# Moved weight loads, moved bias adds and another order of projection and attention in a fused cross-attention and feed-forward kernel

## The diff under test

Output weights of group 0 are loaded inside the probability exchange of unit 1, and split in slot -1 in place of slot 0. Keys and values of group 1 are loaded in slots 0 and 1. The two value halves of later groups are loaded in slots 7 and 0. The base weights of the feed-forward part are issued in slot `LAST` ahead of the probability exchange. `bo` is loaded in slot 0 and added to y by GpSimd in slots 1 to 8, once each y row has had its first projection added. The row turns of the first stage come one job earlier. A query product runs ahead of the late key and value jobs. In slots up to `LAST` with fewer than two products, projection precedes attention. From slot `LAST` + 1 the next probability split is ordered at the end of the slot before; where no scores are left, `turn_za` follows `base_low`.

```diff
@@ -46,7 +46,7 @@
 LATE_JOBS = {-3: (28, 29), -2: (30, 31)}
 ROWS = [0, 4, 1, 5, 2, 6, 3, 7]
 
-TURNS = {10: 0, 13: 1, 16: 2, 19: 3}
+TURNS = {9: 0, 12: 1, 15: 2, 18: 3}
 
 
 FIRST_ORDER = [("a", 1), ("b", 1), ("a", 2), ("b", 2), ("a", 6), ("b", 6), ("a", 7), ("b", 7),
@@ -158,7 +158,6 @@
             norm_x = sb("norm_x", [P, 2, HID], within=first)
             xt = sb("xt", [P, 2, C, P], within=first)
             xt_sum = sb("xt_sum", [P, 4, 2, P], within=first)
-            bo_all = sb("bo_all", [P, HID], within=first)
             raw_v = sb("raw_v", [P, C, HID], within=first)
             wv_hi = sb("wv_hi", [P, C, HID], F32R, first)
             wv_lo = sb("wv_lo", [P, C, HID], F32R, first)
@@ -172,7 +171,8 @@
         k_odd = sb("k_odd", [P, B * P])
         v_hi_odd = sb("v_hi_odd", [P, B, P], F32R)
         v_lo_odd = sb("v_lo_odd", [P, B, P], F32R)
-        sb("place_of_kst", [P, 2, HALF])
+        bo_all = sb("bo_all", [P, HID])
+        sb("place_of_kst", [P, HALF])
 
         q_one = sb("q_one", [P, H, HALF])
         q_first = sb("q_first", [P, 2, HALF])
@@ -280,6 +280,10 @@
         def unit(u):
             return 0 <= u < UNITS
 
+        def projects_first(u):
+
+            return u <= LAST and len(slot_products(u)) < 2
+
         def by_head(raw):
 
             return raw.rearrange("p a h i -> p h a i")
@@ -347,7 +351,7 @@
                     sp.wait_ge(scored, B * (g - 1))
                 sp.dma_start(k_t[g % 2][:, :], k_kept[g, :, :]).then_inc(k_in[g % 2], 16)
 
-            def load_vs(g):
+            def load_v_half(g, half):
 
                 for i in range(2):
                     s = g // H
@@ -355,10 +359,12 @@
                     sp.wait_ge(vlo_spilled[i], 16 * H * (s + 1))
                 if g >= 2:
                     sp.wait_ge(attended, B * (g - 1))
-                sp.dma_start(v_hi[g % 2][:, :, :].bitcast(F32), vhi_kept[g, :, :, :]).then_inc(v_in[g % 2], 16)
-                sp.dma_start(v_lo[g % 2][:, :, :].bitcast(F32), vlo_kept[g, :, :, :]).then_inc(v_in[g % 2], 16)
-
-            def swap_blocks(t):
+                if half == 0:
+                    sp.dma_start(v_hi[g % 2][:, :, :].bitcast(F32), vhi_kept[g, :, :, :]).then_inc(v_in[g % 2], 16)
+                else:
+                    sp.dma_start(v_lo[g % 2][:, :, :].bitcast(F32), vlo_kept[g, :, :, :]).then_inc(v_in[g % 2], 16)
+
+            def swap_blocks(t, first_o=False):
 
                 kept = pt_kept[t % 2, :, :, :]
                 sp.wait_ge(turned, t + 1)
@@ -366,6 +372,10 @@
                     rows = slice(a * BLK, (a + 1) * BLK)
                     sp.dma_start(kept[:, a, :].rearrange("(c j) x -> j c x", c=H),
                                  turned_32[rows, :, :, :].rearrange("j c h i -> j c (h i)")).then_inc(pt_out, 16)
+                if first_o:
+                    sp.wait_ge(k_done, 2 * G)
+                    for h in range(H):
+                        load_o(0, h)
                 if t >= 2:
                     sp.wait_ge(ptlo_stored, t - 1)
                 sp.wait_ge(pt_out, 16 * H * (t + 1))
@@ -398,7 +408,6 @@
             load_v(1, 0)
             load_v(1, 1)
             spill_v(3)
-            sp.dma_start(bo_all[:, :], bo.to_broadcast([P, HID])).then_inc(bo_in, 16)
             for m in range(4, B):
                 spill_v(m)
             load_wk(2)
@@ -419,9 +428,12 @@
                 sp.wait_ge(vhi_spilled[i], 16 * B)
                 sp.wait_ge(vlo_spilled[i], 16 * B)
             load_k(0)
-            load_vs(0)
+            load_v_half(0, 0)
+            load_v_half(0, 1)
             for u in range(FIRST_SLOT, UNITS):
                 g, w = divmod(u, B)
+                if w == 0 and 1 <= g < G - 1:
+                    load_v_half(g + 1, 1)
                 if w == 1 and 0 <= g < G - 1:
                     load_o(g + 1, 0)
                     load_o(g + 1, 1)
@@ -437,26 +449,29 @@
                 if w == 5 and 0 <= g < G - 2:
                     load_k(g + 2)
                 if w == 7 and 0 <= g < G - 2:
-                    load_vs(g + 2)
+                    load_v_half(g + 2, 0)
+                if u == 0:
+                    load_k(1)
+                    for i in range(2):
+                        sp.wait_ge(k_spilled[i], 16 * G)
+                    sp.dma_start(bo_all[:, :], bo.to_broadcast([P, HID])).then_inc(bo_in, 16)
+                if u == 1:
+                    load_v_half(1, 0)
+                    load_v_half(1, 1)
+                if u == LAST:
+                    for c in range(C):
+                        sp.wait_ge(wo_lo_done, H * (G - 1) + c + 1)
+                        sp.dma_start(raw_o[:, c, :], w_base[c, :, :]).then_inc(rawo_in[c], 16)
                 if unit(u + 3):
-                    swap_blocks(u + 3)
+                    swap_blocks(u + 3, u == max(LATE_JOBS))
                 for n in LATE_JOBS.get(u, ()):
                     spill_k(JOBS[n][1])
-                if u == max(LATE_JOBS):
-                    for h in range(H):
-                        load_o(0, h)
-                    load_k(1)
-                    load_vs(1)
                 if u == LAST - 3:
                     sp.wait_ge(wq_lo_done, NQ * G)
                     sp.dma_start(la_raw, lora_a).then_inc(ffn_in, 16)
                     sp.dma_start(rw_raw, router_w).then_inc(ffn_in, 16)
                     sp.dma_start(lb_raw, lora_b).then_inc(ffn_in, 16)
                     sp.dma_start(base_all, b_base.to_broadcast([P, HID])).then_inc(base_in, 16)
-                if u == LAST:
-                    for c in range(C):
-                        sp.wait_ge(wo_lo_done, H * (G - 1) + c + 1)
-                        sp.dma_start(raw_o[:, c, :], w_base[c, :, :]).then_inc(rawo_in[c], 16)
             for b in range(B):
                 sp.wait_ge(out_added, b + 1)
                 sp.dma_start(out[b, :, :], y[:, b, :]).then_inc(out_stored, 16)
@@ -496,11 +511,10 @@
                 nc.gpsimd.tensor_tensor(rstd[:, first:first + count], var_eps[:, first:first + count],
                                         minus_half[:, 0:count], ALU.pow).then_inc(rstd_done, 1)
 
-            def add_bo(j):
-                if j == 0:
+            def add_bo(b):
+                if b == 0:
                     pool.wait_ge(bo_in, 16)
-                pool.wait_ge(rows_normed, j + 1)
-                b = ROWS[j]
+                pool.wait_ge(y_added, b + 1)
                 nc.gpsimd.tensor_tensor(y[:, b, :], y[:, b, :], bo_all[:, :], ALU.add).then_inc(bo_added, 1)
 
             def x_low(i):
@@ -566,8 +580,6 @@
             low_k(3)
             for i in range(4):
                 x_low(i)
-                add_bo(2 * i)
-                add_bo(2 * i + 1)
                 if i in (1, 2):
                     low_k(3 + i)
             sums(0, "a")
@@ -589,23 +601,27 @@
 
             for u in ALL_SLOTS:
                 g, w = divmod(u, B)
-                if unit(u + 1):
+                if unit(u + 1) and u <= LAST + 1:
                     pt_low(u + 1)
-                if w == 0 and 0 <= g < G:
-                    for h in range(2 if g else 0, H):
-                        low_o(g, h)
+                if w == 0 and 1 <= g < G:
+                    low_o(g, 2)
+                    low_o(g, 3)
                 for g_, i in slot_products(u):
                     n = NQ * g_ + i + RING
                     if n < NQ * G:
                         if n % NQ in (0, 2):
                             sums(n // NQ, "a" if n % NQ == 0 else "b")
                         low_q(n)
-                if w == 7 and 0 <= g < G - 1:
-                    low_o(g + 1, 0)
-                    low_o(g + 1, 1)
+                if w == 7 and -1 <= g < G - 1:
+                    for h in range(2 if g >= 0 else H):
+                        low_o(g + 1, h)
+                if 1 <= u <= B:
+                    add_bo(u - 1)
                 if u in (LAST, LAST + 1):
                     base_low_part(2 * (u - LAST))
                     base_low_part(2 * (u - LAST) + 1)
+                if LAST < u < UNITS - 2:
+                    pt_low(u + 2)
                 if LAST <= u < UNITS:
                     b = u - LAST
                     if b:
@@ -787,28 +803,28 @@
             for u in ALL_SLOTS:
                 turn, mix = ffn_batches(u)
                 g, w = divmod(u, B)
-                if unit(u + 1):
+                if unit(u + 1) and u <= LAST + 1:
                     store_pt(u + 1)
-                if w == 0 and 0 <= g < G:
-                    for h in range(2 if g else 0, H):
-                        high_o(g, h)
+                if w == 0 and 1 <= g < G:
+                    high_o(g, 2)
+                    high_o(g, 3)
                 if unit(u + 3):
                     exps(u + 3)
                 if mix is not None:
                     store_zat(mix)
-                for n in LATE_JOBS.get(u, ()):
-                    store_k(JOBS[n][1])
                 for g_, i in slot_products(u):
```

(30 more changed lines are left out.)

## The computation

```python
x = x + xattn(layernorm(x), ctx)       # xattn: softmax(q k^T * scale) v, then @ Wo + bo
x = x + ffn(layernorm(x))
# ffn: z @ W_base.T + b_base + sum_e alpha_e * (z @ A_e.T) @ B_e * 2
#      alpha = softmax(log(prior + eps) + z @ router_W.T + router_b) over the 4 active experts
```

## Baseline

| | before |
|---|---|
| time, median of 3 (lowest to highest) | 620.41 us (617.59 to 621.57) |
| profiled execution, its own time | 620.08 us |
| its span | 618.3 us |
| PE busy | 583.2 us (94%) |
| DVE busy | 357.8 us (58%) |
| ACT busy | 328.9 us (53%) |
| POOL busy | 323.7 us (52%) |
| chain that ended last, by engine | PE 51%, POOL 18%, issue 9%, DVE 9%, DMA 5%, ACT 5% |

### One profiled run, no edit

How to read it: one execution, slowest core, us unless ns; L and a number is a source line. 1 busy time by engine, 2 the same in 40 slices (tenths; PEclk the granted TensorE clock), 3 DMA queues, 4 the chain that set the end, 5 groups by cost and what they waited for, 6 DMA issues and landing times.

```text
span 618.3 us, 9010 instructions
## 1 busy us (share of the span) xinstructions
PE 583.2 (94%) x2822; PEld 480.2 (78%) x2822; DVE 357.8 (58%) x607; ACT 328.9 (53%) x971; POOL 323.7 (52%) x340
## 2 busy tenths in 40 slices
PE   7999989978999999999999999999999999399897
PEld 6888878856888878887888888788888887377676
DVE  3477720345567557655765665566566656468764
ACT  4355475445656665665755566566647646243422
POOL 1458987454557364746645464754556324342321
PEclk9999999989999999999999999999999999789999
DMA  8975465265634553554554456445535445312301
GB/s 287 342 212 176 159 205 170 69 207 151 185 105 146 153 162 104 163 148 134 152 154 136 105 151 186 134 141 152 147 107 145 117 111 147 102 36 51 103 34 52
DMA packets 86608, 88.75 MB, mean 144 GB/s; under 512 B 8721, under 2 KB 59921, under 8 KB 86561
## 3 DMA queue, kind: packets, MB, share of 16 engines
q1 hardware_dynamic: 86560, 88.17, 48.4%
HBM read 56.68 MB, written 31.46 MB: 143 GB/s over the span
## 4 chain that ended last, share of the span: by engine, by line
PE 51%; POOL 18%; issue 9%; DVE 9%; DMA 5%; ACT 5%; SPq 2%; POOLq 0%; ACTq 0%; DVEq 0%
PE out_ps L1188 18%; PE score_ps L1163 5%; POOL sum_q L478 5%; POOL pt_lo L478 4%; POOL wq_lo L478 4%; ACT prob L712 3%; PE att_ps L1092 3%; DMA pt_kept<-turned 2%; PE att_ps L1094 2%; PE att_ps L1093 2%; PE qy_ps L1092 2%; PE qy_ps L1094 2%; PE qy_ps L1093 2%; PE qx_ps L1092 2%; PE qx_ps L1093 2%
## 5 line engine op out<-in xcount | busy, mean ns | idle before, releaser
L712 ACT ACTIVATE prob<-score_ps,neg_max 128x128 f32<-128x128 f32 x256 | 90.4, 365 | 123.9 <-DVE neg_max L920 123.9
L478 POOL TENSOR_TENSOR wq_lo<-sum_q,wq_hi 128x256 fp32r<-128x256 f32 x64 | 49.8, 785 | 115.6 <-ACT wq_hi L621 115.4
L1188 PE MATMUL out_ps<-wo_hi,ot_hi 128*128 128x512 f32 x256 | 103.0, 402 | 1.2 <-POOL wo_lo L478 1.1
L1188 PE MATMUL out_ps<-wo_hi,ot_lo 128*128 128x512 f32 x256 | 101.1, 395 | 0.0
L1188 PE MATMUL out_ps<-wo_lo,ot_hi 128*128 128x512 f32 x256 | 100.7, 393 | 0.0
L478 POOL TENSOR_TENSOR pt_lo<-pt_raw,pt_hi 128x512 fp32r<-128x512 f32 x64 | 82.4, 1287 | 25.5 <-ACT pt_hi L621 25.2
L948 DVE TENSOR_TENSOR y<-out_ps,y 128x512 f32<-128x512 f32 x64 | 44.1, 690 | 43.0 <-PE out_ps L1188 43.0
L478 POOL TENSOR_TENSOR wq_lo<-raw_q,wq_hi 128x256 fp32r<-128x256 f32 x48 | 35.4, 742 | 49.9 <-ACT wq_hi L621 49.9
L725 ACT ACTIVATE ot_hi<-att_ps,bias_v 128x512 fp32r<-128x512 f32 x64 | 44.3, 692 | 32.2 <-PE att_ps L1094 32.1
L1188 PEld LDWEIGHTS out_ps<-wo_hi,ot_hi 128*128 128x128 f32 x256 | 48.8, 190 | 13.3 <-POOL wo_lo L478 1.9
L1188 PEld LDWEIGHTS out_ps<-wo_hi,ot_lo 128*128 128x128 f32 x256 | 48.7, 190 | 11.3
(11 more groups left out here) (182 smaller groups left out, 1261.8 us busy)
## 6 DMA issues: line engine op xcount, KB each, us to landing
pt_kept<-turned SPq DMA_DIRECT2D x256, 64.0 KB, 1.8
pt_raw<-pt_kept SPq DMA_DIRECT2D x64, 256.0 KB, 2.7
raw_q<-in_wq SPq DMA_DIRECT2D x32, 256.0 KB, 3.4
raw_o<-in_wo SPq DMA_DIRECT2D x32, 256.0 KB, 3.2
vhi_kept<-vst_hi SPq DMA_DIRECT2D x16, 256.0 KB, 3.2
vlo_kept<-vst_lo SPq DMA_DIRECT2D x16, 256.0 KB, 3.0
k_kept<-kst SPq DMA_DIRECT2D x16, 256.0 KB, 3.2
ctx_raw<-in_ctx_t SPq DMA_DIRECT2D x8, 256.0 KB, 6.3
```

The source lines that it names most:

```text
L478: return nc.gpsimd.tensor_tensor(dst, a, b, ALU.subtract)
L712: last = nc.scalar.activation(prob[:, h, :], score_ps[:, par, h * P:(h + 1) * P], ACT.Exp, bias=neg_max[:, par, h:h + 1], accum_out=exp_su ...
L1188: ins = nc.tensor.matmul(out_ps[:, :], s[:, par, cols], m[:, h, :], start=(h == 0 and i == 0), stop=(h == H - 1 and i == 2))
```

## Timing with the edit

Slower: a run takes 2.3% more time than it did.

The changed kernel takes 633.67 us (median of 4 runs, 630.6 to 636.91) against 619.0 us before in the same comparison (617.57 to 621.57). The ratio is 1.0233, 95% interval 1.0154 to 1.0312: it is slower, by 1.5 to 3.1%, where a gain had been forecast. The profiled execution took 636.91 us, the longest of the four; its span is 635.1 us.

What follows compares the result with a forecast made beforehand. TensorE was taken to bound the kernel, losing time in a few places. Gains of 3 + 5 + 9 + 2 + 1 less 3 us made 17 us, so 603 us was predicted, range 594 to 612.

Steps and rivals of the forecast that it cites:

- projection ahead of attention in the steady slots: Steady slots: counted as a gain, 1 us together with low probability halves no longer queuing behind the reciprocal root after 580 us.
- the end of the kernel: After 580 us: low probability halves no longer queue behind the reciprocal root; 1 us together with the steady slots' projection order.
- the 23.9 us that TensorE waits for low probability halves: Whole kernel: TensorE's total wait for low halves of the transposed probabilities, 9.9 us of it at one point.
- loads that hold the probabilities up: Slower case: moved loads delay probabilities by one 4.82 us landing at two places, eight adds cost 10 us; 640 us, chance 0.04.
- the stretches at 90 and 130 us: 90 to 110 us and 130 to 150 us: gains counted as 3 us and 5 us.
- adds and collisions: First group: a loss of 3 us for bias adds and queue collisions.
- the base weights: 490 to 560 us: issued ahead of the probability traffic, they remove most of the long wait; 9 us, and 2 of clock.
- the stretch at 90 us: 90 to 110 us: GpSimd is late, the eight output-bias adds leave this stretch; 3 us gained.
- the stretch at 130 us: 130 to 150 us: earlier output weights, moved key and value loads, product ahead of last key jobs; 5 of 9.8 us gained.

## Looking back

### Why the prediction was wrong

It forecast a gain of 17 us, to 603 us; the kernel lost about 15.

- The step that failed is the one that counted projection ahead of attention in the steady slots among the gains, at 1 us together with the end of the kernel. It is the main cause of the outcome: with that order taken back and all else of the change kept, the kernel took 611.07 us in place of 633.67, so the order costs 22.6 us. Put alone into the kernel before, it raised 618.46 to 635.05 us.
- How it costs this: an attention needs its probabilities split, into a high half by ScalarE and a low half by GpSimd. The next probabilities are split only after the attention before them, and at a group's end GpSimd has 2.5 us of output-weight halves ahead of that split. This chain is 5.6 us long. Projection used to lie between the two attentions, and gave TensorE 6.4 us to do. Ahead of the attention in the last slot of a group it leaves 3.6 us. TensorE then waits 1.97 us in the first slot of groups 2 to 6, which costs 2.5 us of time a group or, where the granted clock fell behind the wait, 3.9 us. In the first slot of group 1, where a bias add stands in the queue too, it waits 3.19 us, which costs 6.2 us (0.9 us of it is also lost with the order taken back). From unit 7 to unit 48 that sums to 21.4 us. With the weight halves cut to one column the wait was 0.37 us and the kernel took 615.42 us.
- In slot 56, the first of the last group, the same order puts the projection ahead of attention where the new group's output weights are still being split: four waits of 2.9 us in all, at 542 to 548 us. With the order taken back, none of the four stands. The forecast gave the order no price in that slot.
- The prediction gave no reason for the order but the 23.9 us that TensorE waits for low probability halves. 9.9 us of this stood at one point, and in the steady groups the waits were 0.35 us twice a group, in slots whose order did not change (they are 0.35 us after, too). From 200 to 500 us of the kernel before they are this row (total us, times, longest):

```profile
PE att_ps L1092 <- POOL pt_lo L478: 3.6, 10, 0.4
```

- So there was next to nothing to gain by it, and 0.7 us of slack at the boundary to lose (before, GpSimd was done with its half 0.7 us ahead of TensorE's attention). Both could be read from the trace before: the end of one attention, the start of the next, and the end of GpSimd's half between them.
- The way to a slower time that the prediction named, loads that hold the probabilities up, was not it: ScalarE's idle time that ended with the probabilities' DMA fell from 19.9 to 1.2 us, and was 7.0 us with the order taken back.
- The other terms, but for the end, went the forecast way. In the trace of the kernel with the order taken back, against that of before: the stretches at 90 and 130 us gave 6.2 us (8 predicted); the first group lost 4.2 us (3 predicted for adds and collisions), and bias adds stand ahead of the low halves there, but no run took them out; the base weights gave 10.2 us between units 48 and 57 (9 + 2 predicted); the end gave 1.1 us up to the last projection and lost 2.0 us behind it (1 gained was predicted, with the steady slots), which no run took apart. That sums to 11.0 us between these two executions; between the medians, 618.46 and 611.07 us, it is 7.4 us. So the rest of the change was worth less than half of the 17 us too.
- For the stretch at 90 us the forecast blamed the eight bias adds of the kernel before. In its trace they run at 51 to 84 us, ahead of that stretch; the 1.9 us of idle time in it are gone all the same.
- In the stretch at 130 us 2.7 us were lost again: the wait for the low probability half in slot 0 grew from 2.86 to 5.56 us, since GpSimd now makes four output-weight halves (4.96 us in its timeline) before it. The prediction had named this, and still counted 5 us for the stretch. TensorE's waits before and after, and GpSimd's timeline after:

```profile
133.91 0.80 PE L1092 MATMUL att_ps<-pt_hi,v_hi_even 128*128 128x512 f32 x1 [2.86 <-POOL pt_lo L478]
...
133.64 0.79 PE L1113 MATMUL att_ps<-pt_hi,v_hi_even 128*128 128x512 f32 x1 [5.56 <-POOL pt_lo L493]
...
126.96 4.96 POOL L493 TENSOR_TENSOR wo_lo<-raw_o,wo_hi 128x512 fp32r<-128x512 f32 x4
```

The Trainium skill, "Perfetto Trace Analysis", section "Optimization Strategy", says to find the gaps on the engine that matters, then what releases it, and then to make those dependencies start sooner or complete faster. The trace agrees with the method: the boundary gap leads to GpSimd's half, and cutting the work ahead of it short took the gap from 1.97 to 0.37 us. The same section says of a gap that repeats that there may not be enough SBUF or PSUM for the next tile (buffer count, tile sizes). The high probability half has one buffer here, and its split waits for the attention before; no run here tried a second one.

### What to carry to other kernels

Before two instructions of the busiest engine change places, measure what each of them covers: the engine's work between two uses of a shared buffer, against the chain on the other engines that refills it, in the stretch where that chain is longest. A slack of 0.7 us in 6.4 us does not show in any list of waits. And when a change has many parts, a part of small expected gain that is repeated in every group deserves the most care: here it cost 22.6 us, and all the others together gained 7.4.

### What had not been expected of the hardware

Behind a wait of 1.97 us TensorE's clock stood at its lower level (1.2 of 2.4 GHz) at some boundaries and not at others, in one and the same execution, though the work ahead of the wait was the same. In the kernel after, the mean granted clock was 0.72 and 0.76 in these two stretches, each of which takes in the end of such a wait:

```profile
256.00:262.00 6.00, 4.48 (x13) 3.53 (x14) 2.97 (x5) 3.33 (x11) 6.00 (x7) 0.72 0.44 153
...
430.00:437.00 7.00, 5.21 (x16) 4.17 (x17) 2.97 (x5) 3.60 (x13) 7.00 (x7) 0.76 0.43 142
```

while over 290 to 390 us, with two waits of the same length, it stayed at 1.00. The matmuls at the lower clock started 0.43 us apart in place of 0.23 us, and the group lost 1.4 us more (3.9 against 2.5). The four runs of the kernel after spread from 630.6 to 636.91 us, and the longer ones have the lower mean clock (0.972 against 0.982 and 0.985). The Trainium skill, "TensorE: Matmul & The Clock Gate", section "What's actually happening", says that the clock has two states, set by how busy TensorE has been lately; the two spacings here fit that.
